# Node rows kept in f32 and added by VectorE, messages folded in one f32 product

### What is the reference?

```python
xn  = layernorm(x)                                    # 1250 x 512
msg = relu(xn[src] + edge_attr @ W_e + b_e)           # 21250 x 512, edge_attr 21250 x 64
agg = segment_sum(msg, dst)                           # 1250 x 512
h   = (1 + eps) * xn + agg
h   = silu(bn(h @ W1 + b1)); h = silu(bn(h @ W2 + b2))
x   = x + h
# then: x + experts(layernorm(x)): top-k tokens of each of 16 experts, two matrix products, scatter-add
```

### What was edited?

The table and the gathered rows are f32 (still 2,048 bytes). TensorE makes only the two edge products per tile; the bias sits in two extra rows of the low one. VectorE adds the gathered row, times 8, into the PSUM bank, and ScalarE's relu writes the f32 message. The fold is one f32 product per tile with the 64-column one-hot as the stationary side and 512 message columns, so a step's sum has the nodes on the partitions; ScalarE copies it to SBUF, and TensorE turns it with four f32 transposes before VectorE adds it. In the prologue the order of VectorE's work is changed, the splits are gone, half of the node columns are scaled by VectorE, and small loads move from ScalarE's queue to SyncE's. The diff, cut to its core:

```diff
-        node_rows = nc.dram_tensor("node_rows", (N, 2 * H), F16).ap()
+        node_rows = nc.dram_tensor("node_rows", (N, H), F32).ap()
...
-            return (j + 1) // 2 - (j == 1)
+            return j // 2
...
-        onehot = [edge_take(P, J * WIN // 2).bitcast(F16).rearrange("p (j c) -> p j c", j=J) for _ in range(2)]
+        edge_hi_T = [edge_take(ED + 2, J * 64).bitcast(F16).rearrange("p (j c) -> p j c", j=J) for _ in range(2)]
+        onehot = [edge_take(P, J * WIN).rearrange("p (j c) -> p j c", j=J) for _ in range(2)]
...
-        rows = big[0:P + 1, 0:half].bitcast(F16).rearrange("p (s w h) -> p s w h", w=2, h=H)
-        late_rows = [pair16[i][0:P + 1].rearrange("p w a (s h) -> p (w a s) h", h=H)
-                     .rearrange("p (s w) h -> p s w h", w=2) for i in range(2)]
+        rows = big[0:P, 0:half].rearrange("p (s h) -> p s h", h=H)
+        late_rows = [pair16[i][0:P].rearrange("p w a h -> p (w a h)").bitcast(F32)
+                     .rearrange("p (s h) -> p s h", h=H) for i in range(2)]
 
         def row(r, j):
 
-            return rows[:, r * J + j, :, :] if r < 2 else late_rows[r - 2][:, j, :, :]
-
-        msg = big[0:P, half:2 * half].bitcast(F16).rearrange("p (s w h) -> p s w h", w=2, h=H)
-        tabs = msg
...
+        msg = big[0:P, half:2 * half].rearrange("p (s h) -> p s h", h=H)
...
+            for g in range(NT // XG):
+                sp.wait_ge(xn_ready, (g + 1) * XG)
+                for r0, r1 in SPRAY:
+                    sp.dma_start(by_tile(node_rows)[r0:r1, g * XG:(g + 1) * XG, :],
+                                 xn[r0:r1, g * XG:(g + 1) * XG, :]).then_inc(tab_out, 16)
...
-            for g in range(NT // XG):
-                sp.wait_ge(tab_lo, (g + 1) * XG)
-                for r0, r1 in SPRAY:
-                    sp.dma_start(rows16_t(node_rows)[r0:r1, g * XG:(g + 1) * XG, :],
-                                 tabs[r0:r1, g * XG:(g + 1) * XG, :, :].rearrange("p t w h -> p t (w h)")
-                                 ).then_inc(tab_out, 16)
-
-            sp.wait_ge(be_lo, 1)
-            for to in (rows, late_rows[0][:, 0:J], late_rows[1][:, 0:J]):
-                to = to[P:P + 1].rearrange("p s w h -> p s (w h)")
-                sp.dma_start(to, be16[:].rearrange("p w h -> p (w h)").unsqueeze(1)
-                             .to_broadcast([1, to.shape[1], 2 * H])).then_inc(be_rows, 16)
...
-                    act.wait_ge(xn_ready, t + 1)
-                    act.activation(tabs[:, t, 0, :], xn[:, t, :], ACT.Copy).then_inc(tab_hi, 1)
...
+            def edge_columns(b):
+
+                turned = bank[5][:].bitcast(F16)[:, 0:J * 128].rearrange("p (j c) -> p j c", j=J)
+                act.activation(edge_T[b][:, :, 0:P], turned[:, :, 0:P], ACT.Copy)
+                act.activation(edge_hi_T[b][0:ED, :, 0:P], turned[0:ED, :, 0:P], ACT.Copy).then_inc(edge_cp, 1)
...
+            def sum_copy(n, b):
+                act.wait_ge(folded, n * J + J)
+                act.wait_ge(sum_turned, n + 1)
+                act.activation(fold_sum[:], bank[6 + b][0:WIN, :], ACT.Copy, scale=1.0 / E_SCALE).then_inc(sum_out, 1)
...
-                    act.wait_ge(msg_ps, CREDIT + n * J + j + 1)
+                        edge_columns(1 - b)
+                    act.wait_ge(row_used, CREDIT + n * J + j + 1)
                     act.wait_ge(folded, n * J + j + 1)
-                    act.activation(msg[:, b * J + j, 0, :], bank[j][0:P, :],
-                                   ACT.Relu).then_inc(msg_hi, 1)
-
-            act.wait_ge(tab_out, 16 * NT)
+                    act.activation(msg[:, b * J + j, :], bank[j][0:P, :], ACT.Relu).then_inc(msg_ready, 1)
...
-            def table_lows(g):
-                for t in range(g * XG, (g + 1) * XG):
-                    dve.wait_ge(tab_hi, t + 1)
-                    dve.tensor_tensor(tabs[:, t, 1, :], xn[:, t, :], tabs[:, t, 0, :], ALU.subtract).then_inc(tab_lo, 1)
...
+            dve.wait_ge(src_in, 32)
+            dve.tensor_copy(ends_f[1], ends[1]).then_inc(ends_f_ready, 1)
+            statistics(0)
+            dve.wait_ge(dst_in, 32)
+            dve.tensor_copy(ends_f[0], ends[0]).then_inc(ends_f_ready, 1)
+            norm_terms(0)
+            dve.wait_ge(ends_ps, 1)
+            dve.tensor_copy(src_i[:], by_lane(bank[5])).then_inc(src_i_ready, 1)
+            statistics(1)
...
-                return dve.scalar_tensor_tensor(out=window, in0=bank[6 + b][:, 0:HK * WIN]
-                                                .rearrange("p (k n) -> p k n", k=HK), scalar=1.0 / E_SCALE,
-                                                in1=window, op0=ALU.mult, op1=ALU.add)
+                return dve.tensor_tensor(window, bank[6 + b][:, 0:HK * WIN].rearrange("p (k n) -> p k n", k=HK),
+                                         window, ALU.add)
...
+                r = place % 2 * 2 + b
                 for j in range(J):
-                    dve.wait_ge(msg_hi, n * J + j + 1)
-                    dve.scalar_tensor_tensor(out=msg[:, b * J + j, 1, :],
-                                             in0=bank[j][0:P, :], scalar=0.0,
-                                             in1=msg[:, b * J + j, 0, :], op0=ALU.max,
-                                             op1=ALU.subtract).then_inc(msg_lo, 1)
-                    if j == 1:
+                    dve.wait_ge(edge_ps, n * J + j + 1)
+                    dve.wait_ge(row_in[r][part(j)], rows_landed(w, g, r, place, j))
+                    dve.scalar_tensor_tensor(out=bank[j][0:P, :], in0=row(r, j), scalar=E_SCALE,
+                                             in1=bank[j][0:P, :], op0=ALU.mult, op1=ALU.add).then_inc(row_used, 1)
+                    if j == 2:
+                        dve.wait_ge(sum_turned, n + 2)
                         dve.wait_ge(acc_done, n + 1)
                         accumulate(n, b).then_inc(acc_done, 1)
...
             def fold(j, b):
 
-                for p in range(2):
-                    for k in range(HK):
-                        last = pe.matmul(bank[6 + b][:, k * WIN:(k + 1) * WIN],
-                                         msg[:, b * J + j, p, k * 128:(k + 1) * 128], onehot[b][:, j, :],
-                                         start=(j == p == k == 0), stop=(j == J - 1 and p == 1 and k == HK - 1),
-                                         skip_group_check=True)
+                last = pe.matmul(bank[6 + b][0:WIN, :], onehot[b][:, j, :], msg[:, b * J + j, :],
+                                 start=(j == 0), stop=(j == J - 1), skip_group_check=True)
                 last.then_inc(folded, 1)
+
+            def turn_sum(b):
+
+                for k in range(HK):
+                    last = pe.transpose(bank[6 + b][:, k * WIN:(k + 1) * WIN], fold_sum[:, k * 128:(k + 1) * 128],
+                                        ident[0:WIN, 0:WIN])
+                last.then_inc(sum_turned, 1)
 
             def edge_product(j, b):
                 pe.matmul(bank[j][0:P, :], edge_T[b][:, j, 0:P], We_hi[:], start=True, stop=False,
                           skip_group_check=True)
-                return pe.matmul(bank[j][0:P, :], edge_T[b][:, j, 0:P], We_lo[:], start=False, stop=False,
-                                 skip_group_check=True)
+                pe.matmul(bank[j][0:P, :], edge_hi_T[b][:, j, 0:P], We_lo[0:ED + 2, :], start=False, stop=True,
+                          skip_group_check=True).then_inc(edge_ps, 1)
 
             def step(w, g, b, place):
 
                 n = w * SB + (g * 2 + b)
-                r = place % 2 * 2 + b
                 pe.wait_ge(edge_cp, n + 1)
                 for j in range(J):
-                    pe.wait_ge(msg_lo, n * J + j + 1)
+                    pe.wait_ge(msg_ready, n * J + j + 1)
+                    if j == 2:
+                        pe.wait_ge(sum_out, n + 1)
                     edge_product(j, b)
-                    pe.wait_ge(row_in[r][part(j)], rows_landed(w, g, r, place, j))
-                    for p in range(2):
-                        last = pe.matmul(bank[j][0:P, :], ident_scaled[0:P + 1, 0:P], row(r, j)[:, p, :],
-                                         start=False, stop=(p == 1), skip_group_check=True)
-                    last.then_inc(msg_ps, 1)
                     if j == 0:
                         pe.wait_ge(acc_done, n + 1)
                     fold(j, 1 - b)
                     if j == 0:
                         edge_transposes(n + 1, 1 - b)
+                    if j == 2:
+                        turn_sum(b)
```

More of the change, by code:

```diff
@@ L63, in gnn_ffn_kernel @@
     SPRAY = ((0, 112), (112, P))
-    rows16_t = lambda table: table.rearrange("(t p) w -> p t w", p=P)
+    by_tile = lambda table: table.rearrange("(t p) w -> p t w", p=P)
     W1_t = W1.rearrange("(k p) f -> p k f", p=128)
@@ L281, in gnn_ffn_kernel @@
         iotas = sem("iotas"); consts = sem("consts")
```

(157 more changed lines are left out.)

66 lines of the change are left out of this document (34 added, 32 removed).

### What does the profiler show before the change?

How to read it: one execution, slowest core, us unless ns; L and a number is a source line. 1 busy time by engine, 2 the same in 40 slices (tenths; PEclk the granted TensorE clock), 3 DMA queues, 4 the chain that set the end, 5 groups by cost and what they waited for, 6 DMA issues and landing times.

```text
span 684.8 us, 13074 instructions
## 1 busy us (share of the span) xinstructions
PE 544.1 (79%) x4701; PEld 410.3 (60%) x4701; DVE 373.8 (55%) x950; ACT 289.1 (42%) x556; POOL 293.2 (43%) x247
## 2 busy tenths in 40 slices
PE   2377987879788888879999995720499999999991
PEld 1254654556455555555555554510499999999990
DVE  6635866667576756676648836878613233232110
ACT  2953644446355545456548206320023333333330
POOL 1087887788878888820000000000225354453431
PEclk9999999999999999999999998855589999999996
DMA  8569787888978788946403006750048989943322
GB/s 201 153 161 219 200 207 205 197 212 196 225 194 217 201 195 207 189 98 227 141 1 123 1 0 216 231 222 0 20 138 239 272 247 257 258 116 56 57 30 27
DMA packets 75284, 108.80 MB, mean 159 GB/s; under 512 B 32139, under 2 KB 36803, under 8 KB 75246
## 3 DMA queue, kind: packets, MB, share of 16 engines
q0 software_dynamic: 43712, 53.95, 33.8%
q1 hardware_dynamic: 30364, 53.80, 26.2%
q10 hardware_dynamic: 1170, 0.55, 0.5%
HBM read 95.25 MB, written 12.79 MB: 158 GB/s over the span
## 4 chain that ended last, share of the span: by engine, by line
PE 50%; POOL 19%; issue 10%; DMA 8%; DVE 8%; ACT 3%; DVEq 0%; POOLq 0%; ACTq 0%; SPq 0%
PE bank L1231 12%; PE bank L1388 10%; PE bank L1401 10%; POOL big L444 9%; POOL pair L444 9%; DMA pair<-node_rows,edge_home 4%; PE bank L1212 3%; PE bank L1247 3%; DMA big<-node_rows,edge_home 2%; PE bank L1414 2%; PE bank L1197 1%; PE bank L1190 1%; PE bank L1378 1%; PE bank L1369 1%; PE bank L1199 1%
## 5 line engine op out<-in xcount | busy, mean ns | idle before, releaser
L884 DVE SCALAR_TENSOR_TENSOR big<-bank,big 125x512 f16<-125x512 f32 x170 | 116.9, 689 | 82.4 <-ACT big L571 80.7
L571 ACT ACTIVATE big<-bank 125x512 f16<-125x512 f32 x170 | 101.5, 597 | 129.2 <-PE bank L1212 129.2
L454 POOL DMA_INDIRECT big<-token_rows,idx x32 | 32.5, 1016 | 266.6 <-DVE idx L1097 256.9
L444 POOL DMA_INDIRECT big<-node_rows,edge_home x90 | 111.9, 1243 | 57.8 <-issue 55.3
L444 POOL DMA_INDIRECT pair<-node_rows,edge_home x80 | 97.9, 1223 | 24.4 <-issue 24.1
L1190 PEld LDWEIGHTS bank<-edge_home,big 125*128 125x128 f16 x1400 | 66.5, 99 | 38.5 <-issue 6.8
L1212 PE MATMUL bank<-big,ident_scaled 126*125 126x512 f16 x180 | 56.1, 394 | 21.4 <-DMA big<-node_rows,edge_home 21.0
L1197 PE MATMUL bank<-edge_home 128*125 128x512 f16 x170 | 71.5, 421 | 1.3 <-ACT edge_home L551 1.3
L1190 PE MATMUL bank<-edge_home,big 125*128 125x64 f16 x1400 | 71.0, 195 | 1.3 <-DVE big L884 1.3
L1212 PE MATMUL bank<-pair,ident_scaled 126*125 126x512 f16 x160 | 52.4, 410 | 21.0 <-DMA pair<-node_rows,edge_home 21.0
L1199 PE MATMUL bank<-edge_home 128*125 128x512 f16 x170 | 67.5, 397 | 0.0
(11 more groups left out here) (215 smaller groups left out, 960.7 us busy)
## 6 DMA issues: line engine op xcount, KB each, us to landing
raw<-in_L_ffn_w SPq DMA_DIRECT2D x12, 1024.0 KB, 6.6
pair<-in_L_ffn_w SPq DMA_DIRECT2D x8, 1024.0 KB, 7.5
pair<-in_edge_attr SPq DMA_DIRECT2D x36, 140.0 KB
raw<-in_L_gnn_W SPq DMA_DIRECT2D x16, 256.0 KB, 6.0
edge_home<-in_L_ffn_w SPq DMA_DIRECT2D x4, 1024.0 KB, 9.8
xs_home<-in_L_ffn_w SPq DMA_DIRECT2D x4, 1024.0 KB, 7.7
aggT<-in_L_ffn_w SPq DMA_DIRECT2D x4, 1024.0 KB, 9.1
xs_home<-in_x SPq DMA_DIRECT2D x5, 448.0 KB
```

The lines of the kernel that those rows point to most:

```text
L444: pool.indirect_dma_start(row(i % RING, j)[0:P].rearrange("p w h -> p (w h)"), None, node_rows, bass.IndirectOffsetOnAxis(src_i[:, i, j:j ...
L454: pool.indirect_dma_start(xg[e % XR][:, a, :], None, token_rows, bass.IndirectOffsetOnAxis(idx[:, e, a:a + 1], 0)).then_inc(xg_in[e % XR], 16)
L571: act.activation(msg[:, b * J + j, 0, :], bank[j][0:P, :], ACT.Relu).then_inc(msg_hi, 1)
L884: dve.scalar_tensor_tensor(out=msg[:, b * J + j, 1, :], in0=bank[j][0:P, :], scalar=0.0, in1=msg[:, b * J + j, 0, :], op0=ALU.max, op1=ALU ...
```

### How fast was the old version?

| what | value |
|---|---|
| median time | 685.05 us |
| profiled execution: its time, span of the trace | 686.63 us, 684.8 us |
| TensorE (PE) busy over the span | 544.1 us, 79% |
| VectorE, ScalarE, GpSimd busy | 373.8 us, 289.1 us, 293.2 us |
| 100 to 200 us: PE, VectorE, ScalarE, GpSimd busy | 84.16, 65.12, 51.13, 80.20 us |
| 100 to 200 us: granted TensorE clock, DMA busy, bytes moved | 0.95, 0.82, 204 GB/s |
| first edge product (L1197) begins | 40.57 us |
| first product with W1 (L1247) begins | 308.43 us |

### What happened to the run time?

The kernel now needs 4.9% more time.

The changed kernel takes 719.22 us (717.48 to 719.73), 1.0494 times the kernel before, with a 95% interval of 1.0477 to 1.0511: 34 us slower, where 679 us was predicted.

The account below looks back on a forecast made before the run. The prediction took GpSimd's gathers to bound the edge stage, with TensorE barely keeping up. Its terms were -7 us (earlier first gather), +3 us (end) and -2 us (earlier first edge product, fewer stops): 679 us, range 671 to 688.

Parts of the forecast that it names:

- GpSimd's pace, 7.57 us per step, stays the bound: Edge stage: GpSimd keeps issuing one gather per 1.52 us, so 170 gathers take about 258 us.
- The first gather comes 7 us earlier: Prologue: without the half-splits and their copies, the first gather starts at 26 to 28 us instead of 34.5 us.
- 2 us more because TensorE would no longer stop for late rows: Edge stage: 2 us saved, as the first edge product also starts earlier and TensorE stops no more for late rows.
- A tile costs TensorE 1.30 us: Edge stage, per tile: 0.43 us left for f16 products plus 0.87 us for one f32 fold.
- A step costs 7.4 us against 7.57 us: Edge stage, TensorE per step: 6.5 us of tiles, 0.3 us edge transposes, about 0.6 us turns; GpSimd takes 7.6 us.
- VectorE's add costs about what its old instruction did and is off the path: Edge stage: VectorE's add costs about its present 0.69 us; the sum has no term for it.
- The end costs 3 us more: End of the edge stage: five folds, a copy and turns cost 3 us more than before.
- The rival, a step of 8.0 us from clock dips and long turns, 692 us: Edge stage: TensorE's clock dips and longer f32 turns make 34 steps last 272 us, about 692 us; slower had chance 0.17.

### Why was the prediction wrong?

The kernel became 34 us slower (719.22 against 685.15 us, ratio 1.0494, 1.0477 to 1.0511) where 6 us faster was forecast. The main cause is the one-hot as a 64-column stationary side between products whose stationary side has 125 columns. TensorE then does not load the next weights during the running product, on either side of the fold. It pays 1.58 us per tile instead of 1.30 us, and becomes the engine that sets the pace. With nothing changed but the width of that side in all five folds of a step, 128 columns for 64 and the extra output rows ignored, the kernel took 684.03 us (0.9993 of before, 0.9971 to 1.0015), and with the five folds of a step put in a row, still 64 columns wide, 684.02 us (0.9977, 0.9958 to 0.9996). Each alone gives all 35 us back. The step of the forecast that failed is the cost of a tile on TensorE.

- **GpSimd's pace, 7.57 us per step, stays the bound.** Wrong as forecast, right once the delay was gone. Before, 66 gathers began in 100 us; after, 62, with GpSimd waiting for VectorE to free slots and VectorE waiting for TensorE, which had no idle time. With the folds widened there were 67. The two engines stay nearly level even then: TensorE's own step was 7.29 us, and it had no idle time from 100 to 200 us.
- **The first gather comes 7 us earlier.** Right: 26.83 us instead of 34.46 us, 7.6 us. With the folds widened the last gather too began 8.8 us earlier than before the change (285.70 instead of 294.47 us). In the changed kernel TensorE set the pace, and only 2.9 us reached its first edge product (37.64 instead of 40.57 us). The first edge columns were copied by 33.71 us, and TensorE then stood idle for 4.6 us. By the program it still had to wait for VectorE's copy of two small parameter tables, which ended at 35.70 us; what took the 1.9 us after that is not shown. The forecast counted the 7 us, and 2 us more because TensorE would no longer stop for late rows. Those stops, 42 us before the change, did go, but only because TensorE was behind the rows.
- **A tile costs TensorE 1.30 us.** This is the term that was mis-sized: 1.58 us. The sum took 0.43 us for two products, and 0.87 us for the fold, worked out from f32 products of the expert stage. Those all follow products of the same 128-column form, so their rows hold no change of width. The parts measured 0.58 us and 1.00 us. With the one-hot widened to 128 columns they were 0.44 and 0.86 us, so the arithmetic of streaming was right to 0.01 us, and what was missing is the delay of 0.28 us around the fold, where the weight loads do not run ahead.
- **A step costs 7.4 us against 7.57 us.** Measured 8.5 us; with the widened side 7.29 us. The delay is thus about 1.2 us per step. The bound had only 0.2 to 0.3 us of room, so about 1.0 us of it lengthened each of 34 steps, some 33 us. That is nearly the whole loss.
- **VectorE's add costs about what its old instruction did and is off the path.** Right: 693 ns against 689 ns. With the add cut to 128 of 512 columns, the other columns of the gathered row left out, the kernel took 719.52 us in one run, no less.
- **The end costs 3 us more.** Low: from the last step to the first W1 product it was 10.0 us instead of 4.9 us, as the last step's sum is folded, copied, turned and added one after the other. This is 5 us where 3 us was forecast. It also takes back much of what the widened kernel gains from gathers that start 7.7 us earlier: in its trace the first W1 product came 4.9 us earlier than before the change (303.56 instead of 308.43 us). That execution took 680.60 us and was the fastest of ten; the median was 684.03 us, about 1 us less than before. What the other executions lost is not shown.
- **The rival, a step of 8.0 us from clock dips and long turns, 692 us.** It had the right engine and the wrong reason: the granted clock was 1.00 from 44 to 330 us (0.95 in the stage before), and four turns took 0.39 us, less than the 0.6 us assumed. The delay was larger than the rival allowed.

A second explanation fell: that f16 products beside f32 ones cause the delay. With the 128-column side the f32 fold stood between the same f16 products at 0.86 us. With the low part of the message left out, so that all products of a tile were f16, the product before the 64-column side took 0.56 us at half clock and the fold itself 0.57 us; with a 128-column side such a product took 0.42 to 0.43 us.

The Trainium skill, page "TensorE: Matmul & The Clock Gate", section "Step-by-step: what each phase is for", says that TensorE pulls a weight load ahead of a running product when the row groups don't conflict or the load goes to the background buffer. The traces agree for stationary sides of 125 and 128 columns: a load began at 124.51 us while the product of 124.46 us ran. If that held at every change of width, the load of the 64-column side between the edge products would be hidden too. Here it was not: it began with its own product at 125.04 us, and the measurement decides. Which of the two conditions it missed, no run here shows.

### What carries over to other kernels?

Count a product's cost with its neighbours: a stationary side of 64 columns between sides of 125 columns cost 0.28 us per tile here, more than a whole f16 product of 512 columns (0.22 us). Before changing the arithmetic, try to keep the width of the stationary side the same throughout a loop, if need be by loading columns that nobody reads, or to group the narrow products. And where one engine paces a stage with 0.2 us of room for another, a forecast needs start-to-start times of that other engine in the new mixture, not of its parts measured in uniform runs.

### What did the runs show of the hardware?

- A change between stationary sides of 64 and 125 columns kept the weight loads from running ahead, in f32 and in f16. At full clock the product before the narrow one was 0.31 us instead of 0.22 us, the f32 fold 1.00 us instead of 0.86 us, and the first product after it 0.27 us instead of 0.22 us. A row of 64-column folds one after another did not show it (0.86 us each). The four turns, whose side has 128 columns but 64 rows, showed the same: 0.31 us for the product before them and 0.27 us for the first after them, also where all folds were 128 columns wide and in f16. A side of 66 rows between sides of 128 rows did not (0.22 us). What in TensorE does this was not isolated.
- With the f16 fold on a 64-column side, in the run of 734.42 us, TensorE was busy for 100.00 of 100 us by the trace and yet its granted clock stayed at 0.50, that is at 1.2 GHz, from 38 to 340 us. It had begun the stage at that level after 4.8 us without work. The kernel with f32 folds began there too, after 4.6 us without work, but was granted 1.00 from 44 us on. With the f16 fold on a 128-column side the granted clock was 0.81 from 100 to 200 us, with TensorE busy for 72 us of them. A busy share in a trace is no promise of the full clock.
- The f32 fold of 512 columns took 0.86 us, four times an f16 product of 512 columns (0.22 us), and with the widths equal it cost the kernel almost nothing (684.03 against 681.23 us with an f16 fold), since gathers set the pace.
